# The bilinear layer's sparse matrix as dense 128x128 blocks in DRAM instead of gathers per edge

### Which function is being tuned?

```python
src, dst = src[_o], dst[_o]          # _o = argsort(dst)
def _spmm(edge_val, edge_row, edge_col, x, n):
    gathered = edge_val[:, None] * x[edge_col]
    return jax.ops.segment_sum(gathered, edge_row, num_segments=n)
Lf = _spmm(edge_weight, src, dst, x, n)
inter_feature = Lf * x
inter_part1 = (Lf + x) @ W1 + b1
Li = _spmm(edge_weight, src, dst, inter_feature, n)
x = _layernorm(x + inter_part1 + Li @ W2 + b2)
```

### What does the change do?

The matrix (rows `dst`, columns `src`, the weight as value, duplicates summed) is built once as 49x49 float32 blocks of 128x128 in DRAM, 2,401 blocks of 64 KB. `plan_blocks` works out, within the device, which tiles touch which blocks: a tile of one `src` window spans a range of `dst` windows, and each pair of tile and block is a visit, 4,080 slots in 510 groups of eight. `build_blocks` goes through them: GpSimd makes each tile's weighted `src` mask, VectorE each visit's `dst` mask, TensorE adds their product into one of 32 blocks in PSUM, and ScalarE copies finished banks of four blocks out and writes zeros in their place. `spread_blocks` is run twice: it streams the blocks in chunks of seven and multiplies each with one window of nodes, 49 products to a sum. The count of relations becomes products of its own beside the first pass. Both node stores and the gathers of this layer go. The branch for edges that arrive out of order is rewritten as well (`reorder_by_dst`), and `PAD_NODE` fills unused slots. The core of the diff:

```diff
+BLOCKS = REAL_WIN * REAL_WIN
+VISITS = TILES + HALF * REAL_WIN
+VISIT_GROUPS = VISITS // G
+VCOLS = -(-VISITS // P)
+BANK = 4
+BANKS = -(-BLOCKS // BANK)
+BCOLS = -(-BANKS // P)
+RING = 8
+UNITS = RING * BANK
+TURNS = -(-TILES // P)
+WORDS = 2 * G + 2
+CHUNK = 7
...
+def plan_blocks(nc, k, locals_, tile_done):
...
+        def _(pe):
+            for n in range(TURNS):
+                wide = -(-(TILES - n) // TURNS)
+                last_one = nc.tensor.transpose(ps_t[0:wide, n, :], rec[:, n:TILES:TURNS, 0], k.ident[:])
+            last_one.then_inc(turn, 1)
+            for half in range(2):
+                pe.wait_ge(shifted, 1)
+                if half:
+                    pe.wait_ge(copied, 1)
+                for n in range(16):
+                    last_one = nc.tensor.transpose(ps_v[:, n, :], rows[:, half * 16 + n, :], k.ident[:])
+                last_one.then_inc(turn_v, 1)
...
+            pool.wait_ge(indexed, 1)
+            pool.wait_ge(wrote, 16 * 2)
+            for j in range(VCOLS):
+                nc.gpsimd.indirect_dma_start(rows[:, j, :], None, k.turned, At(tile_i[:, j:j + 1], 0)
+                                             ).then_inc(fetched, 16)
...
+            for j in range(VCOLS):
+                c.step(nc.vector.tensor_scalar(hit[:], first[:], visit[:, j:j + 1], 0.0, ALU.is_le, ALU.add,
+                                               accum_out=tile[:, j:j + 1]))
+            c.step(nc.vector.tensor_scalar(tile_i[:], tile[:], -1.0, None, ALU.add))
+            v.sem_inc(indexed, 1)
...
+            c.did(nc.vector.tensor_scalar(words[:, :, 0:G], by_group(at_i[:]), UNITS - 1, None, ALU.bitwise_and))
...
+            c.step(nc.vector.tensor_sub(rows[:], rows[:], shift[:].unsqueeze(2).broadcast_to([P, VCOLS, P])))
+            v.sem_inc(shifted, 1)
+            for half in range(2):
+                v.wait_ge(turn_v, half + 1)
+                nc.vector.tensor_copy(locals_.rearrange("e (p j) -> e j p", j=VCOLS)[:, half * 16:(half + 1) * 16, :],
+                                      ps_v[:]).then_inc(copied, 1)
...
+def build_blocks(nc, k, locals_, tile_done):
...
+            def body(g, s, u):
+                sp.wait_ge(evicted, g + 1)
+                sp.sem_inc(stick, 1)
+                sp.dma_start(k.blocks[:, bass.ds(g * BANK, BANK), :], stage[:, s]).then_inc(stored[s], 16)
+            each_group(sp, body, BANKS)
+            for s in range(SLOTS):
+                sp.wait_ge(stored[s], (BANKS - s + SLOTS - 1) // SLOTS * 16)
+        @block.gpsimd
+        def _(pool):
+            for g in range(GROUPS):
+                s = g % SLOTS
+                if g >= SLOTS:
+                    used = pool.value_load(tile_done[0:1, g - SLOTS + 1:g - SLOTS + 2],
+                                           min_val=1, max_val=VISIT_GROUPS)
+                    pool.wait_ge(done, used)
+                    pool.sem_inc(ptick, 1)
+                for t in range(G):
+                    last = nc.gpsimd.tensor_scalar(tile_hot[:, s * G + t, :], k.count[:], rec[:, g * G + t, 1:2],
+                                                   rec[:, g * G + t, 2:3], ALU.is_equal, ALU.mult)
+                last.then_inc(weighted, 1)
+        @block.vector
+        def _(v):
+            nc.vector.memset(zeros[:], 0.0).then_inc(cleared, 1)
+            def body(g, s, u):
+                if since(g, SLOTS):
+                    v.wait_ge(done, g - (SLOTS - 1))
+                    v.sem_inc(vtick, 1)
+                nc.vector.tensor_tensor(row_hot[:, s], k.count[:].unsqueeze(1).broadcast_to([P, G, P]),
+                                        locals_[:, bass.ds(g * G, G)].unsqueeze(2).broadcast_to([P, G, P]),
+                                        ALU.is_equal).then_inc(marked, 1)
+            each_group(v, body, VISIT_GROUPS)
+        @block.scalar
+        def _(act):
+            bank = lambda n: ps[:, n * BANK:(n + 1) * BANK, :].rearrange("p u f -> p (u f)")
+            act.wait_ge(cleared, 1)
+            act.wait_ge(landed, 32)
+            for n in range(RING):
+                nc.scalar.copy(bank(n), zeros[:]).then_inc(zeroed, 1)
+            def evict(g, n, u):
+                s = n % SLOTS
+                end = act.value_load(bank_end[0:1, bass.ds(g, 1)], min_val=1, max_val=VISIT_GROUPS)
+                act.wait_ge(done, end)
+                act.sem_inc(atick, 1)
+                if since(g, SLOTS):
+                    act.wait_ge(stored[s], u * 16)
+                    act.sem_inc(atick, 1)
+                nc.scalar.copy(stage[:, s].rearrange("p u f -> p (u f)"), bank(n)).then_inc(evicted, 1)
+            def clear(g, n):
+                act.wait_ge(evicted, g + 1)
+                nc.scalar.copy(bank(n), zeros[:]).then_inc(zeroed, 1)
+            def both(g, n, u):
+                evict(g, n, u)
+                clear(g, n)
+            for n in range(RING):
+                both(n, n, n // SLOTS)
+            with act.Fori(1, BANKS // RING) as i:
+                for n in range(RING):
+                    both(i * RING + n, n, i * (RING // SLOTS) + n // SLOTS)
+            for g in range(BANKS // RING * RING, BANKS):
+                both(g, g % RING, g // SLOTS)
+        @block.tensor
+        def _(pe):
+            pe.wait_ge(landed, 32)
+            def body(g, s, u):
+                pe.reg_load(visit_regs, plan[0:1, bass.ds(g * WORDS, 2 * G)])
+                at = [pe.snap(r, min_val=0, max_val=UNITS - 1) for r in visit_regs[0:G]]
+                of = [pe.snap(r, min_val=0, max_val=SLOTS * G - 1) for r in visit_regs[G:2 * G]]
+                free = pe.value_load(plan[0:1, bass.ds(g * WORDS + 2 * G, 1)], min_val=1, max_val=BANKS + RING)
+                made = pe.value_load(plan[0:1, bass.ds(g * WORDS + 2 * G + 1, 1)], min_val=1, max_val=GROUPS)
+                pe.wait_ge(marked, g + 1)
+                pe.sem_inc(etick, 1)
+                pe.wait_ge(zeroed, free)
+                pe.sem_inc(etick, 1)
+                pe.wait_ge(weighted, made)
+                pe.sem_inc(etick, 1)
+                for q in range(G):
+                    last = nc.tensor.matmul(ps[:, bass.ds(at[q], 1), :].rearrange("p u f -> p (u f)"),
+                                            row_hot[:, s, q, :],
+                                            tile_hot[:, bass.ds(of[q], 1), :].rearrange("p u f -> p (u f)"),
+                                            start=False, stop=True, skip_group_check=True)
+                last.then_inc(done, 1)
+            each_group(pe, body, VISIT_GROUPS)
...
+def spread_blocks(nc, k, name, nodes, finish, *outs, counts=False):
...
+        per = REAL_WIN // CHUNK
+        block = ctx.enter_context(nc.Block())
+        @block.sync
+        def _(sp):
+            if counts:
+                sp.dma_start(wins[:], k.pair_win[1][0:TILES // 2].unsqueeze(0)).then_inc(told, 16)
+            for n in range(REAL_WIN * per):
+                if n >= slots:
+                    sp.wait_ge(used, n - slots + 1)
+                sp.dma_start(chunks[:, n % slots], k.blocks[:, n * CHUNK:(n + 1) * CHUNK, :]
+                             ).then_inc(landed[n % slots], 16)
+        def share(sw):
+            return GROUPS * sw // REAL_WIN
+        @block.tensor
+        def _(pe):
+            if counts:
+                pe.wait_ge(told, 16)
+                pe.wait_ge(cleared, 1)
+            for sw in range(REAL_WIN):
+                if sw >= 2:
+                    pe.wait_ge(finished, sw - 1)
+                for c in range(per):
+                    n = sw * per + c
+                    pe.wait_ge(landed[n % slots], (n // slots + 1) * 16)
+                    for q in range(CHUNK):
+                        dw = c * CHUNK + q
+                        last = nc.tensor.matmul(ps_o[:, sw % 2, 0:FEAT], chunks[:, n % slots, q, :],
+                                                nodes[:, dw, :], start=dw == 0, stop=dw == REAL_WIN - 1)
+                    last.then_inc(used, 1)
+                if counts:
+                    for g in range(share(sw), share(sw + 1)):
+                        pe.reg_load(win_regs, wins[0:1, g * GP:(g + 1) * GP])
+                        at = [pe.snap(r, min_val=0, max_val=WIN - 1) for r in win_regs]
+                        pe.wait_ge(marked, g + 1)
+                        for t in range(G):
+                            last = nc.tensor.matmul(ps_c[:, bass.ds(at[t // 2] * RELS, RELS)], hot[:, g % 2, t, :],
+                                                    of_rel[:, g % 2, t, :], start=False, stop=True,
+                                                    skip_group_check=True)
+                        last.then_inc(counted, 1)
+        @block.vector
+        def _(v):
+            c = Chain(v, chain)
+            if counts:
+                nc.vector.memset(ps_c[:], 0.0).then_inc(cleared, 1)
+            for out in outs:
+                c.did(nc.vector.memset(out[:, REAL_WIN:WIN, :], 0.0))
+            for sw in range(REAL_WIN):
```

(222 more changed lines are left out.)

245 lines of the change are left out of this document (184 added, 61 removed).

### What does the profiler show before the change?

One profiled execution on the slowest core, in us unless ns is written; L12 is line 12 of the kernel. 1 busy time (PEld: TensorE's weight loads), 2 busy tenths in 40 slices (PEclk: granted clock), 3 DMA queues, 4 the chain that ended last, 5 costly groups with the idle time before them and its releaser, 6 DMA issues. The chain is left out here.

```text
span 17787.9 us, 232870 instructions
## 1 busy us (share of the span) xinstructions
PE 10051.1 (57%) x53012; PEld 7259.2 (41%) x53013; DVE 9926.8 (56%) x25599; ACT 1418.3 (8%) x2786; POOL 12433.2 (70%) x12265
## 2 busy tenths in 40 slices
PE   0199998773999997733333333333344444655554
PEld 0044444663444446623333323333344444455554
DVE  5877777885777778853333333333455555444444
ACT  0001011221010112210000000000000000111110
POOL 0377777885777778857777767777477777277776
PEclk9999999996555559966555555556666666655555
DMA  0233333331333333321111311112322222211113
GB/s 24 28 109 108 109 109 102 107 106 49 110 108 109 108 102 107 107 60 52 52 52 52 48 54 52 52 52 51 52 70 71 70 70 65 78 50 50 50 50 47
DMA packets 1013506, 1290.87 MB, mean 73 GB/s; under 512 B 529465, under 2 KB 732429, under 8 KB 1013271
## 3 DMA queue, kind: packets, MB, share of 16 engines
q0 software_dynamic: 391808, 692.60, 16.3%
q1 hardware_dynamic: 577814, 595.84, 10.7%
q10 hardware_dynamic: 43776, 1.26, 0.1%
HBM read 993.61 MB, written 289.76 MB: 72 GB/s over the span
## 5 line engine op out<-in xcount | busy, mean ns | idle before, releaser
L1073 POOL DMA_INDIRECT spread_rows<-nodes,spread_slot_index x3456 | 3363.4, 973 | 1262.8 <-issue 1051.1
L809 POOL DMA_INDIRECT maxima_rows<-gat_rows,maxima_slot_index x3456 | 3261.3, 944 | 1296.3 <-issue 974.8
L1155 PE MATMUL spread_ps_sum<-spread_msg,spread_hot 128*128 128x136 f32 (+1 forms) x6912 | 1641.6, 431 | 3117.6 <-DVE spread_msg L1284 1638.8
L1155 PEld LDWEIGHTS spread_ps_sum<-spread_msg,spread_hot 128*128 128x128 f32 x6912 | 1530.7, 329 | 3228.4 <-issue 3228.4
L1073 POOL DMA_INDIRECT mean_rows<-nodes,mean_slot_index x1728 | 1908.5, 1104 | 702.4 <-issue 526.3
L577 POOL DMA_INDIRECT rec_s<-top_sorted_s,top_index x1616 | 1982.8, 1227 | 558.3 <-issue 491.9
L1073 POOL DMA_INDIRECT relate_rows<-nodes,relate_slot_index x1728 | 1757.2, 1017 | 847.6 <-issue 526.0
L881 DVE TENSOR_REDUCE maxima_tile_best<-maxima_ps_z 128x4 f32<-128x512 f32 x3456 | 2338.3, 677 | 10.3 <-PE maxima_ps_z L862 9.6
L859 PE MATMUL maxima_ps_z<-top_ident,maxima_hide 128*128 128x512 bf16 x3456 | 2085.2, 603 | 181.6 <-issue 161.4
L862 PE MATMUL maxima_ps_z<-maxima_scores,top_pick 12*128 12x128 bf16 x13824 | 2081.7, 302 | 0.0
L1189 DVE TENSOR_TENSOR spread_hot<-top_count,top_sorted_s 128x1024 f32<-128x1024 f32 x432 | 529.3, 1226 | 2740.8 <-DMA spread_rows<-nodes,spread_slot_index 2737.6
(11 more groups left out here) (249 smaller groups left out, 11816.3 us busy)
## 6 DMA issues: line engine op xcount, KB each, us to landing
gat_edges<-maxima_rows SPq DMA_DIRECT2D x432, 528.0 KB, 2.8
attend_rows<-gat_edges SPq DMA_DIRECT2D x432, 528.0 KB
maxima_rows<-gat_rows,maxima_slot_index POOLq DMA_INDIRECT x3456
spread_rows<-nodes,spread_slot_index POOLq DMA_INDIRECT x3456
mean_attrs<-in_edge_attr SPq DMA_DIRECT2D x864, 64.0 KB
mean_rows<-nodes,mean_slot_index POOLq DMA_INDIRECT x1728
relate_rows<-nodes,relate_slot_index POOLq DMA_INDIRECT x1728
rec_s<-top_sorted_s,top_index POOLq DMA_INDIRECT x1616
```

The costliest lines, as they stand in the source:

```text
L809: nc.gpsimd.indirect_dma_start(rows[:, s, t, :], None, k.gat_rows, At(slot_index[:, s, t:t + 1], 0)).then_inc(gathered[s], 16)
L1073: nc.gpsimd.indirect_dma_start(rows[:, s, t, :], None, table, At(slot_index[:, s, t:t + 1], 0)).then_inc(gathered[s], 16)
L1155: last = nc.tensor.matmul(sums(b, t // 2), hot[:, s, t, :], msg[:, b, t, :], start=t % 2 == 0, stop=t % 2 == 1)
```

### How long did it take before?

| | before |
|---|---|
| time, median of 3 runs | 17786.64 us (17779.92 to 17786.72) |
| profiled execution, its own time | 17789.46 us |
| its span | 17787.9 us |
| TensorE matmuls busy | 10051.1 us (57%) |
| VectorE busy | 9926.8 us (56%) |
| GpSimd busy | 12433.2 us (70%) |
| ScalarE busy | 1418.3 us (8%) |
| mean granted TensorE clock | 0.69 of 2.4 GHz |
| DRAM read and written | 993.61 MB and 289.76 MB |

### Faster or slower?

Change in run time: +2.7%.

The kernel with the change takes 18267.47 us (median of four, 18264.09 to 18279.48) beside 17786.68 us before: 1.0272 times, 95% interval 1.0255 to 1.029. It is slower by 2.7%.

A forecast was written before the change was run, and what follows sets the result against it. GpSimd's gathers bound the old passes, TensorE's products the build, DRAM each new pass: plan 200 + build 1,500 + passes 900 and 700 = 3,300 us replace 4,650 us, giving 16,450 us, between 15,850 and 17,250 us.

The forecast's parts named there:

- GpSimd's gathers paced the old passes: In the layer's two old passes, 3456 gathers at 973 ns plus 1262.8 us of waits last about 4,630 us; all go.
- TensorE would pace what comes instead: In the new stages, TensorE's products set the pace: up to 4080 visits in the build, then 2401 products in each pass.
- The build: Building the blocks: 4080 products at 0.27 us, 1,100 us, plus 0.8 us for each of 510 groups, 1,500 us in all.
- the term for register work: In the build, an estimated 0.8 us for each of 510 groups for register loads and dynamic addresses, added to the products.
- The two dense passes: Each pass over the blocks takes about 700 us; counting relations beside the first adds 200 us, so 900 and 700 us.
- The 0.27: Time in us of one float32 product, two records, at the high clock, from 1.07 us for four products.
- The DRAM rate: In each dense pass, 157 MB come from DRAM; at 3300 KB in 14.0 us this makes about 700 us.
- The plan: Planning which tiles touch which blocks, a chain of small steps and 32 gathers, adds 200 us.
- the new stages keep TensorE's clock high: The new stages keep TensorE dense, so the high clock holds as in the attention pass, 73% busy and granted 0.92.
- The strongest way to a slower kernel: New stages at low clock, register work not overlapping products: 5,360 us, kernel 18,500 us; chance of slower 0.08.

### Why was the prediction wrong?

The main cause of the outcome is the instruction stream of TensorE in the build of the blocks. Each of the 510 groups of eight visits (pairs of a tile of edges and a block) runs about 4.0 us of address loads, bounds checks, waits and address steps, one after the other, plus a load of 16 registers that takes 1.1 us where its row starts at a multiple of 16 bytes and mostly 4.1 us where it starts 8 bytes past one, as every second row did. That makes 3,453 us, more than the two dense passes saved. With the rows padded so that all start at a multiple of 16 bytes, the whole kernel took 17558.78 us and was faster than before (0.9876 times, interval 0.986 to 0.9893); with all rows 8 bytes off it took 18974.92 us (one execution). With the rows padded and the two single loads of a group folded into the wide one it took 17050.93 us.

The points in turn:

- That GpSimd's gathers paced the old passes, and that they go, held: the layer's passes took 4,550 us, forecast 4,650 with 20 for the stores.
- That TensorE would pace what comes instead held for the build, but by its instructions and not by its products.
- The build was forecast at 1,500 us: 1,100 us of products at the high clock, and 0.8 us in each of 510 groups for register loads and dynamic addresses, called an estimate. This is the step that failed: the term for register work, priced without a row at 0.8 us a group, and its sum with the products. The stream takes 6.75 us a group on average (a mean load of 2.6 and 4.15 for the rest), over eight times the estimate, and it is not added to the products: they run behind it, so the build is the longer of the two and not the sum. 3,453 less 1,500 is 1,953 us, while the forecast missed by 18267 - 16450 = 1,817 us. The other terms were forecast too long: the old passes by 100 us, the new ones by 202, the plan by 28.
- The trace of the kernel before had the price of one such load. The line on which its attention passes load windows into registers, 16 at a time, takes 1.1 us on TensorE (count, min/median/max ns), where the estimate had 0.8 us for everything:

```profile
L105 PEldq TENSOR_LOAD <-attend_wins x110: 1103/1117/1292, 3072.6 to 7729.7; - x110
```

- That line loads its 16 words at offsets that are multiples of 16 bytes, so the 4.1 us could not have been read there. With the rows padded the build still took 2,731 us, so of the 1,953 us that the build was longer than forecast 1,231 are the stream priced at a guess, and 722 the address. The address alone decided between slower and faster.
- The two dense passes were forecast at 900 and 700 us and took 835 and 563. A product took 0.23 us (546.7 us for 2,401), not 0.27. The 0.27 was a quarter of 1.07 us for eight records, which has the whole last record of 275 ns in it; the starts of those records lie 0.11 us apart too, which makes 0.23 us a product in a long run. The DRAM rate, taken from a transfer of 3300 KB in 14.0 us (236 GB/s), was not the limit: 281 GB/s were moved in the second pass, and TensorE waited for blocks for 15.5 us.
- The plan was forecast at 200 us and took 172.
- That the new stages keep TensorE's clock high held for the passes (granted 0.88 and 0.99) and not for the build (0.68), where each group behind a slow load ran its products at the low clock. It did not matter there: with bfloat16 products TensorE was busy for 706.55 us at a granted 0.50, and the build took 3,506 us.
- The strongest way to a slower kernel was told as a low clock with register work that does not overlap, 18,500 us. The side was right, but the mechanism was not: register work and products did overlap, and the register work alone was longer. That the size came near is luck: this path had 2,703 us for the build and 2,260 us for both passes, which took 3,453 and 1,398.

The Trainium skill, "Runtime: NRT & Kernel Launch", section "Instruction fetch mechanics", gives about 200 ns for each register that is loaded, even in bulk; the page has loads from HBM in mind, and these come from SBUF. An estimate from that figure is 3.2 us for 16 registers and 3.6 us for 18. The trace agrees in part: 3.8 us for 16 (238 ns each) from a row that is 8 bytes off, but 1.1 us (69 ns each) from one that is not, and 1.6 us for 18. The Trainium skill, "Advanced Engine Details and Errata", section "SBUF Cachelines", has lines of 16 bytes in SBUF. It does not speak of loads into registers, and no run here shows that the lines are the reason.

### What carries over to other kernels?

Where products take their addresses from registers, count the engine's instruction stream as an engine of its own: the loads, checks, waits and address steps of a group, end to end, against the products of that group, and take the longer. The trace has a duration for each of them, by line, under the engine's queue. A table from which registers are loaded in groups should have rows of a multiple of 16 bytes, from a start that is one too. One load for all words of a row was cheaper than one wide load and two single ones with their bounds checks: with two masking steps in place of the checks it saved 508 us in 510 groups. A releaser that the profile names need not be the limit: with one load a group, 502.2 us before the products were put down to VectorE's masks, while the waits for other engines in TensorE's queue added up to 13 us beyond their usual length.

### What did the runs show of the hardware that was not expected?

- A load of 16 registers took 1.1 us at offsets of 16 x n bytes and 3.8 to 4.6 us at offsets 8 bytes past that. The numbers look as if the aligned load goes by four registers at a time and the other one by one: 1106 / 4 = 276 ns, 3808 / 16 = 238 ns, and two registers more on an aligned load cost (1594 - 1106) / 2 = 244 ns each. The first pass has loads of four registers, from multiples of 16 bytes: they took 333 ns in the median (216 of them), hardly more than the 0.3 us of a single one. That a load goes by four or by one is worked out, not shown; offsets of 4 or 12 bytes were not tried.
- A load of a single register took 0.3 us, and its bounds check and register steps, with the gaps between, almost another 0.5 us; two of them, 1.5 us, cost more than the aligned load of 16.
- Float32 products of 128x128 came to 0.23 us each at a granted clock of 0.99. In the build, halving the records, with a granted clock of 0.50 for 0.68, shortened nothing.
